# Order of the first loads, and who splits Q's weights, in a fused attention and gated MLP kernel

### What is the reference?

```
xn  = layernorm(x)                      # x: 2048 x 512
qkv = xn @ Wqkv + bqkv                  # 512 -> 3 x 128
s   = softmax(q @ k.T / sqrt(128)) @ v @ Wo + bo
h   = silu(xn @ Wg.T) * (xn @ Wu.T)     # Wg, Wu: int4 values with group scales, 1792 x 512
g   = silu(h @ Wd.T)
out = x + s * g
```

### Which lines change?

The sync queue now issues x's first group, then the QKV weights in two halves of two row blocks each, then the other groups; before, the weights went out whole on ScalarE's queue. VectorE takes the maxima of the small columns first, then the statistics of the first group, then the maxima of the two weight halves and of both. Q's weights are split as K's were: the high half on ScalarE with the scale in the instruction, the low half on VectorE. V's stay on GpSimd, whose scaling now follows the first group and whose low half follows the first two MLP loads. The K product goes ahead of the second group's transposes.

```diff
@@ sync
             for c in range(NG):
                 sp.dma_start(x_rows[:, t0:t1, :], xv[:, t0:t1, :]).then_inc(x_landed[c], 16)
+                if c == 0:
+                    sp.dma_start(wqkv32[:, 0:2, :], wv[:, 0:2, :]).then_inc(s["weights_landed"], 16)
+                    sp.dma_start(wqkv32[:, 2:4, :], wv[:, 2:4, :]).then_inc(s["weights_rest_landed"], 16)
@@ gpsimd
             normalise_group(0)
+            scale_wv()
+            normalise_group(1)
             load_weights(gate16[:, :, first], gate_q[:, :, first], "gate_landed")
             load_weights(up16[:, :, first], up_q[:, :, first], "up_landed")
-            normalise_group(1)
+            wv_lo()
             load_weights(gate16[:, :, rest], gate_q[:, :, rest], "gate_rest_landed")
             load_weights(up16[:, :, rest], up_q[:, :, rest], "up_rest_landed")
             load_weights(down16[:], down_q, "down_landed")
-            scale_w(0)
-            scale_w(2)
-            w_lo(0, 2)
-            w_lo(2, 3)
             split_k(0)
@@ scalar
-            act.dma_start(wqkv32[:], wqkv.rearrange("(i p) f -> p i f", p=P)
-                          ).then_inc(s["weights_landed"], 16)
             act.dma_start(cols[:], columns).then_inc(s["scales_landed"], 16)
...
             w_hi(1)
+            w_hi(0)
             normalise(ACT_NORMALISES[1])
-            w_hi(0)
-            xn_hi_group(1, 0, 2)
             w_hi(2)
+            xn_hi_group(1, 0, 1)
             act.wait_ge(s["qkv_scales_ready"], 1)
             store_k_hi(0)
+            xn_hi_group(1, 1, 2)
             store_k32(0)
@@ vector
-            statistics(0)
-            dve.wait_ge(s["weights_landed"], 16)
-            nc.vector.reduce_max(absmax[:, 0:1], wqkv32[:], AX_XY, apply_absolute_value=True)
             dve.wait_ge(s["scales_landed"], 16)
...
-            row_statistics(1, 0, 1)
+            statistics(0)
+            dve.wait_ge(s["weights_landed"], 16)
+            nc.vector.reduce_max(w_halves[:, 0:1], wqkv32[:, 0:2, :], AX_XY, apply_absolute_value=True)
+            dve.wait_ge(s["weights_rest_landed"], 16)
+            chain(nc.vector.reduce_max(w_halves[:, 1:2], wqkv32[:, 2:4, :], AX_XY, apply_absolute_value=True))
+            nc.vector.reduce_max(absmax[:, 0:1], w_halves[:], AX_X).then_inc(s["absmax_ready"], 1)
...
-            row_statistics(1, 1, 2)
-            moments(1)
+            row_statistics(1, 0, 1)
...
-            row_statistics(2, 0, 1)
+            row_statistics(1, 1, 2)
+            moments(1)
+            w_lo(1, 1, "wk_ready")
             xn_lo(0)
-            wk_lo()
+            w_lo(0, 2, "wq_ready")
...
+            row_statistics(2, 0, 3)
             xn_lo(1)
-            row_statistics(2, 1, 4)
+            row_statistics(2, 3, 4)
             moments(2)
@@ tensor
+            project_k(0)
             for t in tiles_of(1):
                 transpose_xn(t)
-            project_k(0)
             project_q()
```

More of the change, by code:

```diff
@@ L164, in build @@
         absmax = sb("absmax", [P, 5], F32)
+        w_halves = sb("w_halves", [P, 2], F32)
         absmax_all = sb("absmax_all", [P, 4], F32)
@@ L221, in build @@
         ffn_ps = (bank[3], bank[4], bank[0], bank[1], bank[2], bank[5])
-        names = """weights_landed wo_landed scales_landed residual_landed gate_landed up_landed gate_rest_landed up_rest_landed
-            down_landed out_stored ident_zeroed ident_ready ones_ready v_ones_ready consts_ready absmax_ready absmax_turned row_max_ready row_diag_ready absmax_spread wo_absmax_ready wo_absmax_turned wo_max_ready wo_absmax_spread fit_ready wo_fit_ready w_scaled w_hi_ready wk_ready wqv_ready
+        names = """weights_landed weights_rest_landed wo_landed scales_landed residual_landed gate_landed up_landed gate_rest_landed up_rest_landed
+            down_landed out_stored ident_zeroed ident_ready ones_ready v_ones_ready consts_ready absmax_ready absmax_turned row_max_ready row_diag_ready absmax_spread wo_absmax_ready wo_absmax_turned wo_max_ready wo_absmax_spread fit_ready wo_fit_ready w_scaled w_hi_ready wk_ready wq_ready wv_ready
             wo_hi_ready wo_ready qkv_scales_ready scales_ready stats_ready moments_ready var_ready mul_ready half_ready
@@ L282, in _ @@
             xv = x.rearrange("(t p) h -> p t h", p=P)
+            wv = wqkv.rearrange("(i p) f -> p i f", p=P)
             for c in range(NG):
@@ L313, in normalise, with scale_wv @@
                                         ).then_inc(s["xn_ready"], 1)
-            def scale_w(m):
-                part = slice(m * D, (m + 1) * D)
+            def scale_wv():
+                part = slice(2 * D, 3 * D)
                 pool.wait_ge(s["fit_ready"], 1)
@@ L320, in scale_w, with wv_lo @@
                                         ALU.mult, ALU.add).then_inc(s["w_scaled"], 1)
[L322 to L325, removed]
+            def wv_lo():
+                part = slice(2 * D, 3 * D)
+                pool.wait_ge(s["w_scaled"], 1)
+                pool.wait_ge(s["w_hi_ready"], 3)
                 nc.gpsimd.tensor_tensor(wqkv16[:, 1, :, part], wqkv32[:, :, part],
-                                        wqkv16[:, 0, :, part], ALU.subtract).then_inc(s["wqv_ready"], 1)
+                                        wqkv16[:, 0, :, part], ALU.subtract).then_inc(s["wv_ready"], 1)
             def split_q():
@@ L462, in w_hi @@
                 part = slice(m * D, (m + 1) * D)
-                if m == 1:
+                if m < 2:
                     nc.scalar.activation(wqkv16[:, 0, :, part], wqkv32[:, :, part], ACT.Copy,
@@ L466, in w_hi @@
                 else:
-                    act.wait_ge(s["w_scaled"], 1 if m == 0 else 2)
+                    act.wait_ge(s["w_scaled"], 1)
                     nc.scalar.activation(wqkv16[:, 0, :, part], wqkv32[:, :, part], ACT.Copy
@@ L717, in split_v, with w_lo @@
                                                ALU.mult, ALU.subtract).then_inc(s["v_lo_ready"], 1)
-            def wk_lo():
-                part = slice(D, 2 * D)
-                dve.wait_ge(s["w_hi_ready"], 1)
+            def w_lo(m, n, ready):
+                part = slice(m * D, (m + 1) * D)
+                dve.wait_ge(s["w_hi_ready"], n)
                 nc.vector.scalar_tensor_tensor(wqkv16[:, 1, :, part], wqkv32[:, :, part], fit[:, 0:1],
                                                wqkv16[:, 0, :, part], ALU.mult, ALU.subtract
-                                               ).then_inc(s["wk_ready"], 1)
+                                               ).then_inc(s[ready], 1)
             def reduce_scores(c):
@@ L790, in _ @@
             nc.vector.reduce_max(absmax[:, 2:3], gate_col, AX_XY, apply_absolute_value=True)
-            nc.vector.reduce_max(absmax[:, 3:4], up_col, AX_XY, apply_absolute_value=True
-                                 ).then_inc(s["absmax_ready"], 1)
-            row_statistics(1, 0, 1)
+            nc.vector.reduce_max(absmax[:, 3:4], up_col, AX_XY, apply_absolute_value=True)
+            statistics(0)
[4 more added lines that the diff above has]
+            nc.vector.reduce_max(absmax[:, 0:1], w_halves[:], AX_X).then_inc(s["absmax_ready"], 1)
             dve.wait_ge(s["absmax_turned"], 1)
@@ L1022, in project_q @@
             def project_q():
-                pe.wait_ge(s["wqv_ready"], 1)
+                pe.wait_ge(s["wq_ready"], 1)
                 project(q_ps[:, 0:OWN], 0, slice(0, OWN)).then_inc(s["q_product"], 1)
@@ L1038, in project_v @@
                     else:
-                        pe.wait_ge(s["wqv_ready"], 2)
+                        pe.wait_ge(s["wv_ready"], 1)
                 for t in tiles:
```

### What did one profiled run look like?

How to read it: one execution, slowest core, us unless ns; L and a number is a source line. 1 busy time by engine, 2 the same in 40 slices (tenths; PEclk the granted TensorE clock), 3 DMA queues, 4 the chain that set the end, 5 groups by cost and what they waited for, 6 DMA issues and landing times. The chain is left out here.

```text
span 126.8 us, 2768 instructions; the slowest of 8 cores (124.1 to 126.8 us)
## 1 busy us (share of the span) xinstructions
PE 98.5 (78%) x964; PEld 81.1 (64%) x964; DVE 99.8 (79%) x219; ACT 78.9 (62%) x164; POOL 81.2 (64%) x90
## 2 busy tenths in 40 slices
PE   6921995779899999999799998889959597734600
PEld 6911883658398598589589797678838476522300
DVE  0037693999898685598579789988899999999772
ACT  4002343849377477369995777979969596747720
POOL 6006389779929225070489979955959698688490
PEclk9997579999999999999999999999999999998595
DMA  1999999999999999950000000000000000000004
GB/s 54 186 283 288 342 272 210 239 217 183 165 167 166 178 193 162 193 109 9 0 0 5 0 0 0 0 5 3 0 0 5 0 3 0 0 0 0 5 3 165
DMA packets 6302, 12.07 MB, mean 95 GB/s; under 512 B 272, under 2 KB 2960, under 8 KB 6160
## 3 DMA queue, kind: packets, MB, share of 16 engines
q0 software_dynamic: 2256, 5.51, 27.1%
q1 hardware_dynamic: 3088, 5.24, 14.5%
q10 hardware_dynamic: 944, 1.14, 3.3%
HBM read 16.87 MB, written 0.52 MB: 137 GB/s over the span
## 5 line engine op out<-in xcount | busy, mean ns | idle before, releaser
L370 POOL TENSOR_TENSOR ysum<-ysum,y_part 128x1024 f32<-128x1024 f32 (+1 forms) x13 | 26.9, 2073 | 3.6 <-ACT y_part L523 2.7
L1111 PE MATMUL bank<-xnT,gate 128*128 128x256 f16 x112 | 21.4, 272 | 5.5 <-DVE u L757 4.6
L757 DVE SCALAR_TENSOR_TENSOR g<-bank,gate_dq,g 128x256 f32<-128x256 f32 x36 | 17.2, 477 | 5.5 <-PE bank L1111 3.6
L1111 PE MATMUL bank<-xnT,up 128*128 128x256 f16 x112 | 21.4, 272 | 0.0
L1111 PE MATMUL bank<-h,down 128*128 128x256 f16 x112 | 17.2, 288 | 4.5 <-DVE u L757 2.0
L523 ACT ACTIVATE y_part<-bank,down_dq 128x256 f32<-128x256 f32 x44 | 18.0, 479 | 3.4 <-PE bank L1111 3.4
L757 DVE SCALAR_TENSOR_TENSOR u<-bank,up_dq,u 128x256 f32<-128x256 f32 x36 | 17.0, 473 | 0.0
L681 DVE BATCH_NORM_STATS2 bn<-x_rows 128x6 f32<-128x512 f32 x16 | 10.1, 679 | 8.3 <-DMA x_rows<-x 8.3
L1111 PEld LDWEIGHTS bank<-h,down 128*128 128x128 f16 x112 | 11.0, 102 | 7.9 <-DVE u L757 2.9
L1111 PEld LDWEIGHTS bank<-xnT,gate 128*128 128x128 f16 x112 | 10.1, 98 | 8.7 <-DVE u L757 5.9
L1017 PE MATMUL bank<-xnT,wqkv 128*128 128x256 f16 (+1 forms) x72 | 12.7, 326 | 2.6 <-POOL wqkv L326 1.7
(11 more groups left out here) (122 smaller groups left out, 211.6 us busy)
## 6 DMA issues: line engine op xcount, KB each, us to landing
x_rows<-x SPq DMA_DIRECT2D x3, 1024.0 KB, 18.7
down<-down_q POOLq DMA_DIRECT2D x1, 1792.0 KB, 39.7
gate<-gate_q POOLq DMA_DIRECT2D x1, 1280.0 KB, 23.8
up<-up_q POOLq DMA_DIRECT2D x1, 1280.0 KB, 30.0
x_rows<-x SPq DMA_DIRECT2D x2, 512.0 KB, 9.3
wqkv<-wqkv ACTq DMA_DIRECT2D x1, 768.0 KB, 10.1
x_res<-xT SPq DMA_DIRECT2D x1, 512.0 KB, 28.2
gate<-gate_q POOLq DMA_DIRECT2D x1, 512.0 KB, 13.0
```

The source lines that it names most:

```text
L370: nc.gpsimd.tensor_tensor(ysum[:, js[0]:], ysum[:, js[0]:], y_part[:, tile % Y_RING, js[0]:], ALU.add).then_inc(s["y_added"], 1)
L757: nc.vector.scalar_tensor_tensor(dst, ffn_out(item), scale, dst, ALU.mult, ALU.add).then_inc(s["dve_drained"], 1)
L1111: last = nc.tensor.matmul(ffn_out(item), w, moving, start=(part == 0), stop=(part == 1))
```

### How long did it take before?

| | before |
|---|---|
| time, median of 3 runs | 128.21 us (127.96 to 128.76) |
| the profiled execution's own time | 128.6 us |
| its span, slowest core | 126.8 us |
| spans of the 8 cores | 124.1 to 126.8 us |
| TensorE busy | 98.5 us (78%) |
| VectorE busy | 99.8 us (79%) |
| ScalarE busy | 78.9 us (62%) |
| GpSimd busy | 81.2 us (64%) |
| x's groups, issue to landing | 7.5 us the shortest, 24.9 us the longest |
| QKV weights, issue to landing | 10.1 us |
| columns (bias and scales), issue to landing | 10.8 us |

### Did it help?

The kernel now needs 1.2% more time.

The changed kernel took 130.16 us (median of 20 runs, 128.65 to 131.17) against 128.43 us for the kernel before on the same chips (20 runs): a ratio of 1.0124, 95% interval 1.0105 to 1.0144. It is slower by 1.2%, about 1.6 us. Ratios here leave out runs in which one half of the chip ran over 1% longer than the other at a lower clock, or that took over 1.5% longer than the kernel's fastest run, so they can differ a little from a ratio of the medians. The profiled execution took 130.06 us; the spans of its cores are 124.0 to 128.3 us, where they were 124.1 to 126.8.

What follows compares the result with a forecast made beforehand. The prediction took TensorE before 28 us to be limited by the chain starting with x's loads; the gains along it summed to about 1.5 us, 128.2 - 1.5 = 126.7 us, between 125.2 and 128.4 us.

Steps and rivals of the forecast that it cites:

- Time won before 28 us is carried to the end nearly whole: TensorE, before 28 us: limited by the chain in front (busy 7.0 of 10 us from 18 us), so gains there last.
- x's first group lands 1.8 us earlier, the weights 0.9, and the fit gains 1.8: First loads: x's group near 6.5 us, weights near 10; the fit, following the first group's transposes, about 1.8 us earlier.
- K gains 1.1 us: K product on TensorE: about 1.1 us earlier, as VectorE gives back 0.7 us between the fit and K.
- Q gains 1.6 us, as its wait for GpSimd goes: Q product: its 1.69 us wait goes, the second group's transposes (1.18 us) stand there instead; about 1.6 us earlier.
- VectorE takes over Q's low half, GpSimd is relieved, and the third group's transposes start near 26.8 us: TensorE's third-group transposes: start at about 26.8 instead of 28.24 us, with Q's low half moved from GpSimd to VectorE.
- The stronger rival: Small columns or x's second group hold VectorE back 2 to 3 us: about 129.7 us; slower by over 1% had 0.12.

### Why was the prediction wrong?

The prediction was 126.7 us, 1.5 us faster; the kernel became 1.6 us slower (ratio 1.0124).

**The main cause.** GpSimd's work held up three VectorE instructions behind the fit (the power of two that scales the weights), and the stretch from the fit to the moments (mean and variance) of x's third group took 10.67 us instead of 8.67 on every core. In the new order GpSimd normalises x's second group, issues two MLP loads and makes the low half of V's weights just when VectorE, behind the fit, makes Q's low half and the scales of q, k and v. Q's low half then took 1.13 us beside the normalisation, where K's, of the same shape, took 0.74; the inverse of the fit, on 128x3 numbers, 1.36 us beside the issue of the loads, where it took 0.16 before; the bias 0.91 beside V's low half, where it took 0.34. That is 0.39 + 1.20 + 0.57 = 2.16 us. So the fit came 1.82 us earlier in the mean over the cores, and the transposes of the third group 0.17 us later. The work that moved into this stretch was not the trouble: the second group's second statistic and moments (1.15 us) and Q's low half (0.74 us) fit the 1.89 us that VectorE had idled there in the kernel before.

When only the loads and V's low half were moved out of the way, the inverse took 0.15 us and the bias 0.22, and the ratio fell from 1.0124 to 1.0016 (interval 0.9983 to 1.0049); with TensorE's idles filled as well, the stretch took 8.78 us, 1.89 less, about what these two had lost (1.21 + 0.69 us). That move also let the two loads start earlier, and what this alone is worth is not shown. Q's low half stayed at 1.15 us in that run; no run freed it.

The Trainium skill, "SBUF — State Buffer", section "Who interferes with whom", says that VectorE and GpSimd share one pair of ports as an exclusive lock, for which single-source VectorE instructions in a two-port mode contend, and two-input ones against a GpSimd instruction that reads SBUF; whichever comes second waits for the whole instruction. By that rule the 128x3 instructions end when GpSimd's do, and the trace agrees: 0.14 us after the issue of the load and 0.04 us after V's low half. One point does not fit: the inverse of the fit began at 19.39 us, during the issue of the first load (18.87 to 19.84), and yet waited out the second issue too (19.86 to 20.61), which came after it. In which mode these instructions ran, and so whether this lock is the mechanism, no run here shows; that they wait for GpSimd's work, the move shows.

**The second cause, TensorE's clock.** The new order puts K ahead of the second group's transposes, so that TensorE stands idle 2.40 to 3.14 us ahead of K, where directly ahead of K it had stood 0.42 us at most. Its granted clock is then 0.50 in the stretch behind it (1.2 instead of 2.4 GHz), and K takes up to 2.74 us instead of 1.47. A second idle of 1.94 to 1.96 us ahead of the third group's transposes did the same on four of the eight cores (granted clock 0.61 behind it on core 7), where the way to the third K product took 5.62 to 5.99 us instead of 4.37. Filling both idles with unused products brought 0.4 of a percentage point alone (1.0080); taken away together with the hold-up, 1.8 points (0.9943). With the hold-up gone and only the first idle filled the ratio was 1.0066, and with the second filled too 0.9943, so the second fall is a cost of its own. How the two causes divide the loss is not a sum: each alone keeps the stretch to the moments over 8.8 us on every core (10.65 to 10.68 with the hold-up alone, 9.07 to 10.23 with the low clock alone, 8.8 with neither). And the changed kernel has two last cores. On core 3, whose third K product starts at 34.19 us, the fit came 0.45 us earlier than on the latest core before and the stretch was 1.99 us longer, which is its whole loss against 32.65 us. Core 7, with its fit at 15.41 us, comes to 34.40 by the second fall of the clock. So without the second fall the latest third K product would have come only some 0.2 us earlier, on core 3 (an estimate from these two starts), which fits the little that filling the idles alone brought.

Step by step:

- *Time won before 28 us is carried to the end nearly whole.* Right in kind, and it holds for losses too: the latest third K product moved by +1.75 us (32.65 to 34.40), the time by about 1.6.
- *x's first group lands 1.8 us earlier, the weights 0.9, and the fit gains 1.8.* The landing was mis-sized. VectorE began the first group's statistics 1.0 us earlier in the mean over the cores (7.39 to 6.40 us) and 0.3 us earlier on the core that gets it last (8.35 to 8.05). The last maximum over the weights began 0.15 us earlier (10.83 to 10.68, slowest core to slowest), but on half of them, 0.95 us instead of 1.75. That the fit came 1.82 us earlier in the mean (16.27 to 14.45) is in part luck: 0.8 us of it is a shorter way from the first statistics to the fit (8.88 to 8.05 in the mean), which the prediction didn't count, and how it divides among the steps that were moved is not shown. The metric is the slowest core, and on the latest core the fit gained 0.45 us (17.28 to 16.83). With the load order alone changed the latest fit came 1.54 us earlier (15.74 us) and seven cores carried that to the third K product (31.11 us at the latest, against 32.65); but the eighth waited 2.29 us for x's third group and was held up beside GpSimd, and started it at 31.84, and the kernel won 0.7 us.
- *K gains 1.1 us.* In the mean it was 1.36 us (18.87 to 17.51), on the latest core nothing (19.86 to 19.89).
- *Q gains 1.6 us, as its wait for GpSimd goes.* From the slowest core before to the slowest after it was 0.67 us (22.99 to 22.32), in the mean 0.55, and on core 3, where K, the transposes and Q itself ran at the low clock, Q started only at 24.13. The wait went, as said.
- *VectorE takes over Q's low half, GpSimd is relieved, and the third group's transposes start near 26.8 us.* This step failed. They started at 28.41 us on core 7 and 29.82 on core 3. The prediction took the durations of VectorE's instructions as fixed when it moved work, relieved GpSimd as a whole, and didn't lay the two engines' new orders beside each other, so that it put the hold-up (the 2.0 us by which the stretch behind the fit grew) at nothing; and it took TensorE's clock as 1.00 from 18 us on, though its own order opened an idle ahead of K.
- *The stronger rival: the columns or x's second group hold VectorE up by 2 to 3 us, and the time is 129.7 us.* Neither did. On core 7 the statistics began the moment x landed (issue at 0.73 plus 6.5 is 7.23; they began at 7.25 us), the columns having come at 6.86, and on no core did VectorE wait for x's second group. That the time came near (130.2) is luck: the loss came by another way.

### What carries over to other kernels?

When steps are reordered, lay the new orders of VectorE and GpSimd side by side in time: a duration from the old trace holds only beside the old neighbour, and a tiny VectorE instruction may wait out a whole GpSimd pass or the issue of a load (here 1.36 us instead of 0.16). Look for the idle that a new order opens on TensorE, since the work behind it may run at half the clock (here K in 2.74 us instead of 1.47), and filling one idle can open the next. And take a gain in loading from the slowest core, not from the mean (here the fit gained 0.45 us there and 1.82 in the mean).

### What did the runs show of the hardware that wasn't expected?

- GpSimd's mere issue of a load held up a VectorE instruction on 128x3 numbers: 1.36 us against 0.15. An instruction on 128x1 numbers ran in 0.21 us beside GpSimd's pass over V's weights, in the same place where one on 128x3 took 0.91.
- Putting the first loads in one queue made the two cores of a pair more unequal. From issue, the first group of x landed after 6.6, 4.3, 4.4, 7.3, 6.7, 4.7, 4.7 and 6.5 us on cores 0 to 7, so one core of each pair (0 and 1, 2 and 3, and so on) has it over 1.8 us before the other; before it was 6.5, 7.6, 6.0, 7.5, 7.2, 5.9, 5.2 and 7.2, 1.1 to 2.0 us apart. Which core of a pair is first changes from run to run, and so does the distance: with the load order alone VectorE's first statistics began 0.8 us apart on cores 4 and 5 and 3.0 on cores 2 and 3. The Trainium skill, "HBM Reference", section "Specifications (TRN2)", says that the two cores of a domain share its bandwidth; the pairing in the traces agrees, but no run here had one core of a pair alone.
